# Two fused attention layers on 8 cores: the table that orders all engines' steps is replaced by another, without 18 of its 24 steps of filler products

## The chip, the cores and the metric

The kernel runs on all 8 cores of one Trainium2 chip, two batch elements of the input on each core, with no exchange between cores. The metric is the device time of one execution, in microseconds, of the slowest core.

## What is computed

The input is x, 16 batch elements of 512 rows by 128 features, all in f32. There are two layers, each of the form x = x + s * g on a normalized xn. Cut to what matters:

```python
xn = _layernorm(x)
s = L0_attn(xn)          # 16 heads of 64, one shared key/value head, a null key, causal, softmax, @ Wout
g = _silu(L0_ffn(xn))    # down(silu(gate(xn)) * up(xn)), 384 hidden
x = x + s * g
xn = _layernorm(x)
s = L1_attn(xn)          # 16 heads of 8, causal, softmax, @ W_proj + b_proj
g = _silu(L1_ffn(xn))    # 64 scalars, each through 16 relu units, @ Wout + bout
x = x + s * g
```

## The kernel before, in words

Each engine runs one fixed program. All five programs (SP, POOL, ACT, DVE, PE) are generated by a loop over the same list, `ORDER`, a table written out by hand as text (L107 to L163). A word of it is a step: its name, `@` and the batch element (0 or 1) and, behind a colon, the PSUM bank or banks (0 to 7) that it uses. An engine emits its part of a step where the step stands in the list and skips the steps that it has no part in. So the list is the order of every engine's queue. Bank numbers set who must have drained a bank before the next product may write it: `Flow` (L169) counts the uses of each bank, and `drained` and `filled` are the semaphores waited on.

The steps that matter here, as name, layer, group or head, part:

- `xt` transposes xn; `prep0.p` makes the queries of two heads as three products, `kv` the keys. `sm.0.h.u` are scores of head h, of which DVE takes the row maximum (L857), in three parts u; `mt.0.g` turns the maxima of four heads and SP sends them into the query tile by DMA; `st.0.h.u` are the scores again, transposed and with the maximum subtracted, of which ACT takes the exponent (L641); `av0` is probabilities times values, `den` the sums. `lt`, `rt`, `norm`, `out0` divide by the sums and project. `gate`, `up`, `down` are the feed-forward part.
- Layer 1 has the same steps for groups of four heads: `prep1.g`, `sm.1.g.u`, `mt.1.g`, `st.1.g.u` (exponents at L654), `av1.g`, then `tr`, `att`, `proj`. Its products use a quarter of the rows or of the columns of the array, four beside each other. `s1`, `ex.0` to `ex.7`, `con`, `ffo` are its feed-forward part.
- `warm.n.k` is a filler: n products of 128 rows by 128 columns by 512 moving elements into a bank that nobody reads (L1025 to L1030). 24 such steps hold 50 products.

Batch element 1 follows element 0 by about a third of the kernel, so layer 1 of element 0 lies beside layer 0 of element 1, and layer 1 of element 1 comes last with little beside it. Here "the first stage" is the program from its start to the first `st` step, "the body" from there to the end of `out0` of element 1 (42 to about 216 us on the slowest core), "the tail" what follows.

The filler of PE's program:

```python
                elif kind == "warm":

                    pe.wait_ge(wq_cut, 1)
                    pe.wait_ge(drained(stp), nth(i, stp))
                    for _ in range(stp[1]):
                        mm(bank(stp)[:], wq_lead[:, 0], wq_lead[:, 0:NB], start=True, stop=True)
```

Of the kernel before, what the change touches and what calls it, by code (L numbers as in the profile page):

```python
# [104 lines left out]


ORDER = steps("""  # L107
    ln.0@0 nx.0@0 cut.0@0 xt.0@0:0 cut.2@0 warm.3.0@0:1 prep0.0@0:0 warm.1.1@0:1 kv@0:2 prep0.1@0:0 vs@0:1 prep0.2@0:3
# [4 lines left out]
    st.0.1.1@0:6 st.0.0.2@0:4 st.0.1.2@0:7 sm.0.6.0@0:0 sm.0.6.1@0:6 sm.0.7.0@0:2 sm.0.7.1@0:4 st.0.2.0@0:7
    st.0.2.1@0:5 prep0.4@0:0 st.0.3.0@0:7 st.0.3.1@0:5 sm.0.6.2@0:2 sm.0.7.2@0:3 max.0.1@0 st.0.2.2@0:4 st.0.3.2@0:1
    av0.0.0@0:0 ln.0@1 mt.0.1@0:4 cut.3@0 av0.0.1@0 prep0.5@0:4 sm.0.8.0@0:1 warm.1.12@0:5 sm.0.9.0@0:3 sm.0.9.1@0:7
    sm.0.8.1@0:5 av0.1.0@0:6 sm.0.8.2@0:2 sm.0.9.2@0:0 av0.1.1@0 den.0@0:4 st.0.4.0@0:6 st.0.4.1@0:3 st.0.5.0@0:1
    st.0.5.1@0:7 st.0.4.2@0:6 st.0.5.2@0:5 sm.0.10.0@0:2 sm.0.10.1@0:7 st.0.6.0@0:0 sm.0.11.0@0:6 sm.0.11.1@0:5
    prep0.6@0:2 sm.0.10.2@0:0 st.0.6.1@0:1 st.0.7.0@0:7 st.0.7.1@0:6 av0.2.0@0:3 sm.0.11.2@0:0 max.0.2@0 st.0.6.2@0:1
    st.0.7.2@0:7 nx.0@1 mt.0.2@0:0 prep0.7@0:6 av0.2.1@0 xt.0@1:0 sm.0.12.0@0:7 sm.0.13.0@0:1 sm.0.13.1@0:2
    sm.0.12.1@0:6 av0.3.0@0:5 av0.3.1@0 sm.0.12.2@0:0 sm.0.13.2@0:3 den.1@0 st.0.8.0@0:1 st.0.9.0@0:5 st.0.8.1@0:2  # L120
    st.0.9.1@0:7 st.0.8.2@0:1 st.0.9.2@0:5 sm.0.14.0@0:3 st.0.10.0@0:7 sm.0.15.0@0:1 sm.0.15.1@0:2 sm.0.14.1@0:5
    st.0.11.0@0:3 st.0.10.1@0:7 prep0.0@1:1 sm.0.14.2@0:2 st.0.11.1@0:3 sm.0.15.2@0:7 av0.4.0@0:0 st.0.10.2@0:5
    st.0.11.2@0:2 max.0.3@0 mt.0.3@0:7 down@0:3 av0.5.0@0:7 av0.4.1@0 av0.5.1@0 den.2@0 st.0.12.0@0:2 st.0.13.0@0:0
    st.0.12.1@0:7 st.0.13.1@0:3 st.0.12.2@0:2 st.0.13.2@0:0 st.0.14.0@0:7 st.0.14.1@0:3 st.0.14.2@0:2 st.0.15.0@0:0
    st.0.15.1@0:7 st.0.15.2@0:3 gate.0@1:2 av0.6.0@0:7 prep0.1@1:3 prep0.2@1:0 kv@1:2 av0.6.1@0 av0.7.0@0:3 av0.7.1@0
    vs@1:7 sm.0.0.0@1:0 sm.0.1.0@1:3 sm.0.2.0@1:2 den.3@0 denc@0 sm.0.1.1@1:0 warm.2.14@0:7 lt@0:4 sm.0.2.1@1:7
    warm.1.16@0:0 sm.0.0.1@1:2 sm.0.0.2@1:0 sm.0.1.2@1:3 sm.0.2.2@1:1 warm.2.18@0:6 rt@0:4 warm.1.19@0:6 sm.0.3.0@1:5
    prep0.3@1:7 norm.0@0:4 norm.1@0:0 norm.2@0:6 up.0@1:1 sm.0.3.1@1:3 sm.0.3.2@1:2 gate.1@1:5 up.1@1:7 out0.0@0:4
    out0.1@0 out0.2@0 max.0.0@1 mt.0.0@1:2 norm.3@0:3 norm.4@0:1 norm.5@0:6 norm.6@0:0 gate.2@1:5 up.2@1:7 norm.7@0:2
    out0.3@0 out0.4@0 sm.0.4.0@1:0 sm.0.5.0@1:6 sm.0.6.0@1:1 sm.0.5.1@1:5 sm.0.4.1@1:3 sm.0.4.2@1:7 out0.5@0 out0.6@0  # L130
    st.0.0.0@1:6 st.0.0.1@1:0 sm.0.7.0@1:1 st.0.1.0@1:2 st.0.1.1@1:6 sm.0.6.1@1:0 st.0.0.2@1:5 st.0.1.2@1:2
    prep0.4@1:6 sm.0.7.1@1:1 sm.0.5.2@1:2 sm.0.6.2@1:5 sm.0.7.2@1:7 max.0.1@1 out0.7@0 st.0.2.0@1:6 st.0.3.0@1:1
    st.0.2.1@1:2 st.0.2.2@1:5 st.0.3.1@1:7 st.0.3.2@1:1 mt.0.1@1:2 prep0.5@1:6 sm.0.8.0@1:7 sm.0.8.1@1:1 ln.1@0 nx.1@0
    av0.0.0@1:4 av0.1.0@1:2 sm.0.9.0@1:7 sm.0.9.1@1:6 av0.0.1@1 av0.1.1@1 den.0@1:4 st.0.4.0@1:2 st.0.5.0@1:1
    sm.0.10.0@1:5 st.0.6.0@1:0 st.0.4.1@1:2 st.0.5.1@1:1 st.0.4.2@1:7 st.0.5.2@1:0 sm.0.11.0@1:2 sm.0.11.1@1:1
    sm.0.10.1@1:5 st.0.7.0@1:7 st.0.6.1@1:0 st.0.6.2@1:2 prep0.6@1:6 sm.0.8.2@1:0 sm.0.9.2@1:1 sm.0.10.2@1:7
    sm.0.11.2@1:2 xt.1@0:5 av0.2.0@1:3 max.0.2@1 st.0.7.1@1:6 st.0.7.2@1:0 av0.2.1@1 mt.0.2@1:0 prep1.0@0:56
    prep0.7@1:3 sm.0.12.0@1:0 sm.0.12.1@1:2 sm.0.12.2@1:7 s1@0:1 av0.3.0@1:5 av0.3.1@1 den.1@1 sm.1.0.0@0:5720
    st.0.8.0@1:1 st.0.8.1@1:3 st.0.9.0@1:5 st.0.9.1@1:6 st.0.8.2@1:1 st.0.9.2@1:2 st.0.10.0@1:5 sm.0.13.0@1:6 ex.0@0:1
    st.0.10.1@1:0 sm.0.14.0@1:2 sm.0.15.0@1:5 sm.0.13.1@1:3 sm.0.14.1@1:6 ex.1@0:1 sm.0.13.2@1:7 st.0.10.2@1:0  # L140
    st.0.11.0@1:2 st.0.11.1@1:5 st.0.11.2@1:1 ex.2@0:3 sm.0.14.2@1:2 sm.0.15.1@1:0 sm.0.15.2@1:5 max.0.3@1 av0.4.0@1:6
    av0.4.1@1 mt.0.3@1:5 sm.1.0.1@0:0327 prep1.1@0:65 av0.5.0@1:0 av0.5.1@1 den.2@1 v1@0:7 st.0.12.0@1:6 st.0.13.0@1:2
    st.0.12.1@1:0 st.0.13.1@1:3 st.0.12.2@1:6 st.0.13.2@1:2 sm.1.0.2@0:0735 ex.3@0:1 st.0.14.0@1:6 st.0.14.1@1:0
    st.0.14.2@1:7 sm.1.1.0@0:3165 st.0.15.0@1:0 st.0.15.1@1:7 st.0.15.2@1:3 mt.1.0@0:1 av0.6.0@1:2 sm.1.1.1@0:3516
    av0.6.1@1 av0.7.0@1:3 sm.1.1.2@0:2157 av0.7.1@1 st.1.0.0@0:2610 den.3@1 denc@1 st.1.0.1@0:6237 st.1.0.2@0:0154
    lt@1:2 prep1.2@0:70 down@1:5 rt@1:7 mt.1.1@0:2 con.0@0:4 ex.4@0:0 ex.5@0:1 norm.0@1:7 norm.1@1:5 norm.2@1:3
    norm.3@1:2 norm.4@1:4 ex.6@0:6 ex.7@0:7 out0.0@1:0 out0.1@1 norm.5@1:2 norm.6@1:7 norm.7@1:4 sm.1.2.0@0:6312
    out0.2@1 out0.3@1 sm.1.2.1@0:6475 out0.4@1 out0.5@1 out0.6@1 out0.7@1 con.1@0:5 av1.0.0@0:7 av1.0.1@0
    st.1.1.0@0:5046 ln.1@1 nx.1@1 st.1.1.1@0:7213 warm.2.21@0:0 sm.1.2.2@0:4506 xt.1@1:7 st.1.1.2@0:2451 mt.1.2@0:6
    prep1.3@0:02 prep1.0@1:16 s1@1:5 av1.1.0@0:0 av1.1.1@0 st.1.2.0@0:1274 sm.1.0.0@1:6031 ex.0@1:5 warm.3.24@0:2  # L150
    ex.1@1:7 sm.1.0.1@1:6402 st.1.2.1@0:3175 ex.2@1:3 ex.3@1:4 sm.1.0.2@1:7615 prep1.1@1:03 v1@1:4 mt.1.0@1:5
    st.1.2.2@0:1672 con.0@1:0 sm.1.1.0@1:3671 ex.4@1:4 ex.5@1:5 prep1.2@1:23 av1.2.0@0:6 av1.2.1@0 sm.1.1.1@1:2175
    st.1.0.0@1:3640 st.1.0.1@1:2316 sm.1.1.2@1:7405 ex.6@1:2 warm.1.27@0:3 ex.7@1:7 warm.1.1019@0:3 sm.1.2.0@1:4306
    warm.1.28@0:5 mt.1.1@1:2 st.1.0.2@1:1547 sm.1.3.0@0:0152 sm.1.3.1@0:4637 av1.0.0@1:0 av1.0.1@1 st.1.1.0@1:4251
    sm.1.2.1@1:0634 warm.1.30@0:7 st.1.1.1@1:5271 st.1.1.2@1:0652 sm.1.2.2@1:1743 warm.2.31@0:0 sm.1.3.2@0:6105
    ffo@0:7 mt.1.2@1:3 prep1.3@1:41 av1.1.0@1:0 mt.1.3@0:3 con.1@1:7 av1.1.1@1 sm.1.3.0@1:1347 warm.1.32@0:5
    st.1.2.0@1:0651 warm.1.33@0:3 sm.1.3.1@1:2043 st.1.2.1@1:5761 st.1.2.2@1:5207 sm.1.3.2@1:1463 ffo@1:5
# [1248 lines left out]
```

## Time and profile before

| what | value |
|---|---|
| median of 3 runs | 321.15 us (321.01 to 322.26) |
| profiled execution, span of the slowest core (4) | 319.3 us |
| spans of the 8 cores | 314.2 to 319.3 us |
| mean granted TensorE clock, slowest core | 0.953 |
| mean granted TensorE clock, core with the shortest span (1) | 0.978 |
| PE busy | 288.2 us (90%), 1992 matmuls |
| DVE / ACT / POOL busy | 214.3 / 179.9 / 101.8 us |

The span runs from the first to the last instruction of one core; the median stands 1.85 us above the profiled span. PE is TensorE's matmuls, PEld its weight loads. The granted clock is 1.00 at 2.4 GHz and 0.50 at 1.2 GHz. Busy time of PE includes the time in which a product still drains, so short waits between products don't show as idle.

### The profile page before, as it was taken

The page shows a single profiled execution, that of the slowest core. Times are in us where ns is not written, and L with a number is a line of the kernel's source. Part 1 is how long each engine was busy: PE and PEld are TensorE (multiplying, and loading weights), DVE is VectorE, ACT ScalarE, POOL GpSimd, SP SyncE. Part 2 cuts the span into 40 slices and gives each one's busy share as a digit, 9 for nine tenths or more (in the row PEclk, how much of TensorE's full clock was granted, in tenths as well). Part 3 has the DMA queues.
Part 4 walks back from the last instruction along what each step waited for, and adds up shares of the span by engine and source line. Part 5 has one row for each costly group of instructions (what it writes and reads, how often), then busy time and mean ns, then how long its engine had stood idle before and what let it go on. Part 6 is the DMA issues. An engine that isn't in the chain of part 4 may idle for free.

```text
span 319.3 us, 5896 instructions; the slowest of 8 cores (314.2 to 319.3 us)
## 1 busy us (share of the span) xinstructions
PE 288.2 (90%) x1992; PEld 191.5 (60%) x1992; DVE 214.3 (67%) x740; ACT 179.9 (56%) x363; POOL 101.8 (32%) x146
## 2 busy tenths in 40 slices
...
PEclk9999999999999999999999999999999757796998
...
GB/s 154 295 44 245 152 67 68 69 68 69 66 4 28 104 66 5 30 78 30 69 66 2 2 3 2 4 0 2 3 1 4 0 5 0 4 2 3 2 2 66
DMA packets 10717, 15.04 MB, mean 47 GB/s; under 512 B 1344, under 2 KB 5696, under 8 KB 10688
## 3 DMA queue, kind: packets, MB, share of 16 engines
...
q14 instruction: 13, 0.11, 0.1%
...
## 4 chain that ended last, share of the span: by engine, by line
PE 50%; ACT 9%; DVE 4%; issue 2%; DVEq 0%; ACTq 0%
ACT probs L654 7%; PE bank L1172 6%; PE bank L1226 5%; PE bank L1276 4%; PE bank L1118 4%; PE bank L1094 3%; PE bank L1119 3%; PE bank L1081 3%; PE bank L1134 3%; PE bank L1030 1%; PE bank L1245 1%; PE bank L990 1%; PE bank L1262 1%; PE bank L1253 1%; PE bank L1288 1%
## 5 line engine op out<-in xcount | busy, mean ns | idle before, releaser
L857 DVE CUSTOM_DVE_ANT_0 bank<-bank,res,s_null 128x512 f32<-128x512 f32 (+3 forms) x128 | 62.6, 556 | 6.8 <-PE bank L1081 6.3
L857 DVE CUSTOM_DVE_ANT_0 bank<-bank,res 128x512 f32<-128x512 f32 (+3 forms) x128 | 58.5, 526 | 11.9 <-PE bank L1094 11.5
L641 ACT ACTIVATE probs<-bank 128x384 f32<-128x384 f32 (+1 forms) x96 | 43.9, 533 | 18.7 <-PE bank L1119 18.3
L654 ACT ACTIVATE probs<-bank 128x384 f32<-128x384 f32 (+1 forms) x96 | 42.4, 550 | 10.2 <-PE bank L1134 10.2
L1118 PE MATMUL bank<-q_two,k_lead 128*128 128x256 f32 (+2 forms) x128 | 41.1, 338 | 0.1
L479 POOL TENSOR_SCALAR_AFFINE_SELECT probs<-probs 128x256 f32<-128x256 f32 x64 | 24.8, 416 | 47.5 <-ACT probs L641 47.3
L1172 PE MATMUL bank<-probs,v 128*64 128x384 f32 (+3 forms) x256 | 39.3, 441 | 0.0
L1119 PE MATMUL bank<-q_max,k_rest 128*128 128x256 f32 (+2 forms) x128 | 39.0, 324 | 0.0
L547 ACT ACTIVATE o<-bank 128x512 f32<-128x512 f32 x24 | 14.2, 597 | 36.0 <-PE bank L1276 22.2
L493 POOL TENSOR_TENSOR key_sum<-key_sum,probs 128x512 f32<-128x512 f32 (+1 forms) x32 | 32.2, 1005 | 2.5
L493 POOL TENSOR_TENSOR key_sum<-probs 128x768 f32<-128x768 f32 x16 | 30.2, 1889 | 1.7
L1081 PE MATMUL bank<-k_lead,q_two 128*128 128x256 f32 (+2 forms) x128 | 28.7, 333 | 0.5 <-DMA q_two<-q_rest 0.3
L1172 PEld LDWEIGHTS bank<-probs,v 128*64 128x64 f32 x256 | 16.0, 136 | 21.0 <-issue 19.4
L1118 PEld LDWEIGHTS bank<-q_two,k_lead 128*128 128x128 f32 x128 | 24.1, 188 | 6.4 <-issue 3.2
L857 DVE DVE_READ_ACCUMULATOR2_ANT rowmax<- 128x1 f32 x192 | 27.4, 142 | 0.0
L1119 PEld LDWEIGHTS bank<-q_max,k_rest 128*128 128x128 f32 x128 | 24.1, 189 | 1.4
L1081 PEld LDWEIGHTS bank<-k_lead,q_two 128*128 128x128 f32 x128 | 20.8, 188 | 5.7 <-DVE rowmax L857 1.2
L1030 PE MATMUL bank<-wq_lead 128*128 128x512 f32 x50 | 18.9, 464 | 4.4 <-DVEq L737 2.8
L547 ACT ACTIVATE q_two<-q_max 64x512 fp32r<-64x512 f32 x32 | 20.1, 629 | 0.7
L1226 PE MATMUL bank<-wout,o 128*128 128x128 f32 x128 | 16.6, 276 | 0.0
L822 DVE TENSOR_TENSOR q_rest<-bank,q_max 128x512 fp32r<-128x512 f32 x16 | 11.0, 691 | 7.5 <-ACT q_max L547 7.3
L1015 PE MATMUL bank<-res,xn_b 128*128 128x128 f32 x16 | 3.0, 315 | 14.5 <-DVE xn_b L792 14.4
...
## 6 DMA issues: line engine op xcount, KB each, us to landing
...
x_b<-x_dram SPq DMA_DIRECT2D x2, 256.0 KB, 11.6
...
q_max<-max_t SPq DMA_DIRECT2D x32, 4.0 KB
```

What stands on the lines that cost most here:

```text
L479: last = nc.gpsimd.affine_select(pr[:, j], pr[:, j], [[0, 2], [1, P]], ALU.is_ge, 0.0, base=0, channel_multiplier=-1)
L493: nc.gpsimd.tensor_tensor(total[:, :, 384 - wide:384], (pr[:, :, P:T] if n == 0 else total[:, :, 384 - wide:384]), pr[:, :, at:at + wide], ...
L547: return nc.scalar.activation(out, in_, ACT.Copy)
L641: nc.scalar.activation(probs0[:, h % GH, a:b], ps[:, 0:b - a], ACT.Exp, scale=float(D0) ** -0.5).then_inc(drained(stp), 1)
L654: nc.scalar.activation(probs1[i][:, j, a:b], ps[:, 0:b - a], ACT.Exp, scale=float(D1) ** -0.5).then_inc(drained(name), 1)
L857: last = v.tensor_tensor_reduce(ps[:, at:at + w], ps[:, at:at + w], R("maskq")[:, T - w:T], 1.0, s_null[:, h, qb:qb + 1] if layer == 0 els ...
L1030: mm(bank(stp)[:], wq_lead[:, 0], wq_lead[:, 0:NB], start=True, stop=True)
L1081: last = mm(ps[:, at:at + w], q_two[:, slot(h), P * qb:P * qb + P], k_lead[:, 0:w], start=True, stop=True)
L1118: mm(ps[:, o], k_lead[:, ks], queries(q_two[:, slot(h)], qs), start=True, stop=False)
L1119: last = mm(ps[:, o], k_rest[:, h % 2, ks], queries(q_max[:, slot(h)], qs), start=False, stop=True)
L1172: last = mm(ps[D0 * c:D0 * c + D0, P * kb:T], v0[:, kb, :], pr, start=kb == 0, stop=kb == 2, skip_group_check=True)
L1226: last = mm(ps[:, c], o0[:, p, c], wout[:, p, :], start=p == 0 and n == 0, stop=False, skip_group_check=True)
```

## The change

The words of `ORDER` stand in another order, with other bank numbers. 461 words are left of 479: all steps that compute something are there, once each, and the six `warm` steps of the first stage (24 products). The 18 `warm` steps behind it, with 26 products (7 in the body, 19 in the tail), are gone. Nothing else in the file differs; since the table is two lines shorter, a line n of before is line n-2 after. The table's first lines, of 57 and 55:

```diff
 ORDER = steps("""
-    ln.0@0 nx.0@0 cut.0@0 xt.0@0:0 cut.2@0 warm.3.0@0:1 prep0.0@0:0 warm.1.1@0:1 kv@0:2 prep0.1@0:0 vs@0:1 prep0.2@0:3
-    warm.3.3@0:2 sm.0.0.0@0:0 sm.0.0.1@0:2 sm.0.1.0@0:1 sm.0.1.1@0:3 warm.8.5@0:4 sm.0.2.0@0:1 sm.0.2.1@0:4
...
+    ln.0@0 nx.0@0 cut.0@0 xt.0@0:7 cut.2@0 prep0.0@0:5 warm.8.5@0:0 kv@0:7 prep0.1@0:2 prep0.2@0:5 warm.1.1@0:2 vs@0:6
+    warm.1.6@0:2 sm.0.0.0@0:3 sm.0.1.0@0:5 warm.3.3@0:4 sm.0.1.1@0:6 warm.3.0@0:4 sm.0.0.1@0:4 sm.0.1.2@0:5
...
```

**First stage, PE.** From `xt` of element 0. L1030 (L1028 after) is the filler, L1050 to L1055 (L1048 to L1053) the three products of `prep0`, L1022 (L1020) is `kv`, L1039 (L1037) is `vs`. Before:

```order
L1030 MATMUL bank<-wq_lead 128x512 x3
L1050 MATMUL bank<-x_lead_b,wq_lead 128x512
L1051 MATMUL bank<-x_lead_b,wq_rest 128x512
L1055 MATMUL bank<-x_rest_b,wq_lead 128x512
L1030 MATMUL bank<-wq_lead 128x512
L1022 MATMUL bank<-xf_b,res 128x512
L1050 MATMUL bank<-x_lead_b,wq_lead 128x512
```

and after:

```order
L1048 MATMUL bank<-x_lead_b,wq_lead 128x512
L1049 MATMUL bank<-x_lead_b,wq_rest 128x512
L1053 MATMUL bank<-x_rest_b,wq_lead 128x512
L1028 MATMUL bank<-wq_lead 128x512 x8
L1020 MATMUL bank<-xf_b,res 128x512
L1048 MATMUL bank<-x_lead_b,wq_lead 128x512
```

Four filler products stood ahead of `kv`, three of them ahead of `prep0.0`; now none stands ahead of `prep0.0` and eight between it and `kv`.

**Body, PE, between the sums and their reciprocals.** `lt` (L1202, L1200 after) hands the sums to DVE, `rt` (L1209, L1207) takes their reciprocals back; L1081 (L1079) is `sm.0`, L990 to L992 (L988 to L990) is `gate` or `up`. Before:

```order
L1202 MATMUL bank<-res,den_s 128x128 x4
L1081 MATMUL bank<-k_lead,q_two 128x256
L1081 MATMUL bank<-k_lead,q_two 128x384
L1030 MATMUL bank<-wq_lead 128x512
L1081 MATMUL bank<-k_lead,q_two 128x256
L1081 MATMUL bank<-k_lead,q_two 128x384
L1081 MATMUL bank<-k_lead,q_two 128x256 x3
L1030 MATMUL bank<-wq_lead 128x512 x2
L1209 MATMUL bank<-res,rt_in 128x128 x4
```

and after:

```order
L1200 MATMUL bank<-res,den_s 128x128 x4
L1048 MATMUL bank<-x_lead_b,wq_lead 128x512
L1049 MATMUL bank<-x_lead_b,wq_rest 128x512
L1053 MATMUL bank<-x_rest_b,wq_lead 128x512
L988 MATMUL bank<-x_lead_b,wgu_lead 128x512
L989 MATMUL bank<-x_lead_b,wgu_rest 128x512
L990 MATMUL bank<-x_rest_b,wgu_lead 128x512
L1079 MATMUL bank<-k_lead,q_two 128x512
L1079 MATMUL bank<-k_lead,q_two 128x256
L1079 MATMUL bank<-k_lead,q_two 128x384
L1207 MATMUL bank<-res,rt_in 128x128 x4
```

Three filler products and five score parts stood between the two; now a `prep0`, an `up` and two score parts of element 1 do.

**Tail, PE, around the maxima of group 1 of element 1.** L1245 (L1243 after) is `ex`, L1106 (L1104) is `mt.1.1`, L1094 (L1092) is `sm.1`, L1000 and L1134 (L998, L1132) are `st.1`. Before:

```order
L1094 MATMUL bank<-q_max,q_two 128x256 x4
L1245 MATMUL bank<-q_two,spread 128x512
L1030 MATMUL bank<-wq_lead 128x512
L1245 MATMUL bank<-q_two,spread 128x512
L1030 MATMUL bank<-wq_lead 128x512
L1094 MATMUL bank<-q_max,q_two 128x512 x4
L1030 MATMUL bank<-wq_lead 128x512
L1106 MATMUL bank<-res,key_sum 16x128
L1000 MATMUL bank<-ident_b,maskk_b 128x2x128 x4
```

and after:

```order
L1092 MATMUL bank<-q_max,q_two 128x256 x4
L1243 MATMUL bank<-q_two,spread 128x512
L1092 MATMUL bank<-q_max,q_two 128x512 x4
L1104 MATMUL bank<-res,key_sum 16x128
L1243 MATMUL bank<-q_two,spread 128x512
L998 MATMUL bank<-ident_b,maskk_b 128x2x128 x4
```

The three fillers are gone and one `ex` product stands a step later; `ex.7`, `con.1` and `ffo` are likewise set later in the tail.

## Rows read from the trace of the kernel before

**Rows 1.** The page, second part: granted clock in 40 slices, slowest core (4)
```profile
PEclk9999999999999999999999999999999757796998
```

**Rows 2.** Windows of core 4: us, busy time and instructions by engine, granted clock
```profile
110.00:217.00 107.00, 105.82 (x733) 77.09 (x733) 80.85 (x284) 58.98 (x119) 45.08 (x65) 1.00 0.09 27
...
235.00:260.00 25.00, 23.04 (x158) 13.07 (x156) 20.79 (x80) 18.50 (x37) 0.00 (x0) 0.84 0.01 2
260.00:295.00 35.00, 32.09 (x235) 16.66 (x233) 23.35 (x96) 17.91 (x40) 0.00 (x0) 0.73 0.01 3
```

**Rows 3.** Timeline of PE, core 4, body: fillers, what follows, and `rt`
```profile
108.55 0.62 PE L1030 MATMUL bank<-wq_lead 128*128 128x512 f32 x2
109.00 0.63 PE L1202 MATMUL bank<-res,den_s 128*128 128x128 f32 x4
...
111.30 0.62 PE L1030 MATMUL bank<-wq_lead 128*128 128x512 f32 x2
111.99 0.63 PE L1209 MATMUL bank<-res,rt_in 128*128 128x128 f32 x4
```

**Rows 4.** Timeline of DVE, core 4: the last operation that `rt` waits for
```profile
111.53 0.25 DVE L908 TENSOR_TENSOR rt_in<-bank,p_null 128x64 f32<-128x64 f32 x1
```

**Rows 5.** The chain that ended last, 200 to 320 us, shares by line; fillers on it
```profile
by line: ACT probs L654 15.7%; PE bank L1276 11.6%; PE bank L1094 6.6%; PE bank L1134 6.5%; PE bank L1226 6.3%; issue 3.9%; PE bank L1030 3.5%; PE bank L1262 3.4%; PE bank L1253 3.3%; PE bank L1288 3.3%; PE bank L1000 3.0%; PE bank L1245 2.
...
312.93 0.70 PE bank L1030 x3
```

**Rows 6.** Timeline of PE, core 4, tail: one filler at half clock and its successor
```profile
253.89 0.63 PE L1030 MATMUL bank<-wq_lead 128*128 128x512 f32 x1
254.31 0.63 PE L1245 MATMUL bank<-q_two,spread 128*128 128x512 f32 x1
```

**Rows 7.** Core 4 (span 319.3): first `st` product, last `proj` step, clock over 200:305
```profile
42.08 0.39 PE L1118 MATMUL bank<-q_two,k_lead 128*128 128x512 f32 x1
313.62 0.50 PE L1303 MATMUL bank<-bp_two,ones_two 128*128 128x512 f32 x1
200.00:305.00 105.00, 98.10 (x762) 57.36 (x760) 70.48 (x253) 63.97 (x132) 1.87 (x3) 0.87 0.01 2
```

**Rows 8.** The same of core 1 (span 314.2)
```profile
40.46 0.40 PE L1118 MATMUL bank<-q_two,k_lead 128*128 128x512 f32 x1
308.52 0.50 PE L1303 MATMUL bank<-bp_two,ones_two 128*128 128x512 f32 x1
200.00:305.00 105.00, 96.61 (x798) 56.87 (x797) 72.23 (x270) 63.99 (x132) 1.87 (x3) 0.93 0.01 2
```

**Rows 9.** Core 4 ahead of the clock's first fall: PE's timeline, then one window of 1 us
```profile
249.72 0.38 PE L997 MATMUL bank<-ident_b,maskk_b 128*128 128x128 bf16 x4 [0.32 <-DVE q_max L832]
251.22 0.28 PE L997 MATMUL bank<-ident_b,maskk_b 128*128 128x128 bf16 x2 [0.49 <-ACT probs L654]
252.00:253.00 1.00, 1.00 (x8) 0.79 (x8) 0.78 (x5) 1.00 (x4) 0.00 (x0) 0.50 0.00 0
```

**Rows 10.** Windows of core 0, around `xt` of element 1, and of core 2, around `ex`
```profile
220.00:230.00 10.00, 9.31 (x57) 6.10 (x53) 5.15 (x21) 8.01 (x18) 1.88 (x3) 0.83 0.01 2
235.00:245.00 10.00, 9.25 (x53) 6.10 (x54) 7.52 (x32) 6.89 (x15) 0.00 (x0) 0.83 0.01 2
```

**Rows 11.** Timeline of core 4, first stage: filler, `kv`, its copy, DVE's first maximum
```profile
21.01 0.63 PE L1030 MATMUL bank<-wq_lead 128*128 128x512 f32 x1
21.44 1.89 PE L1022 MATMUL bank<-xf_b,res 128*128 128x512 f32 x2
...
23.37 0.60 ACT L547 ACTIVATE k_lead<-bank 128x512 fp32r<-128x512 f32 x1 [0.22 <-PE bank L1022]
...
27.22 0.75 DVE L857 CUSTOM_DVE_ANT_0 bank<-bank,res,s_null 128x512 f32<-128x512 f32 x1
...
30.72 0.76 DVE L857 CUSTOM_DVE_ANT_0 bank<-bank,res,s_null 128x512 f32<-128x512 f32 x1 [0.41 <-PE bank L1081]
```

**Rows 12.** SP's queue, core 4: one transfer's issue
```profile
23.28 0.59 SPq L409 DMA_DIRECT2D q_two<-q_rest  x1
```

More of the change, by code:

```diff
@@ L113 @@
[L113 to L157, printed above, removed]
```

57 lines of the change are left out of this document (50 added, 7 removed).

## Prediction

> **What bounds the kernel now.** I read the page first: the granted clock reads 9 tenths or more in the first 31 of 40 slices (8 us each), then 7, 5, 7, 7, 9, 6, 9, 9, 8 [rows 1]. So there are two regimes. The windows show them. From 110 to 217 us PE is busy 105.82 of 107 us at full clock while DVE has 80.85 and ACT 58.98 [rows 2]: PE sets the pace, and each product taken out of it can be time saved, unless it stood in a wait. In the tail, 235 to 295 us, PE still reads 92% busy, but at a clock of 0.84 and 0.73, and no other engine is full either (DVE 83% and 67%, ACT 74% and 51%) [rows 2]. There the kernel is a chain that goes from one engine to the next. The chain of waits says so: of its last 120 us no line has more than 15.7%, and the fillers (L1030) have 3.5% [rows 5].
>
> **What half a clock costs.** The eight cores run the same program with the clock falling at different times, so they price it. From the first `st` product to the last `proj` step core 4 takes 313.62 - 42.08 = 271.54 us [rows 7] and core 1 takes 308.52 - 40.46 = 268.06 us [rows 8]. Between 200 and 305 us core 4 is granted 0.87, which is (1 - 0.87) x 2 x 105 = 27.3 us at half clock, and core 1 is granted 0.93, 14.7 us. So 12.6 us more at half clock cost 3.48 us, 0.28 us for each. PE has waits that take in the rest. What comes before a fall [rows 9]: around 250 us PE does `st` and `sm` products of layer 1, a quarter of the array each, with idle pieces of 0.32 and 0.49 us between them, and at 252 us the clock is 0.50.
>
> **The change, part by part.** The sum is made against the profiled span, 319.3 us, of the slowest core; the median of the runs stands 1.85 us above it.
>
> 1. *Seven fillers of the body go.* Two stand start to start with what follows at 109.00 - 108.55 = 0.45 us [rows 3], so 0.23 each, 1.6 for seven at the least. Not all is gained: the pair at 111.30 stands ahead of `rt`, which starts at 111.99, after DVE's last operation for it at 111.53 to 111.78 [rows 3, 4]. That wait stays, though the new order puts a `prep0` and an `up` there, work that is then not to be done later. Bounds 0 and -2.4 (if each took what one of the pair ahead of `rt` did, 0.69 / 2); I take **-1.2**, nearer to the upper end as PE bounds this stretch.
>
> 2. *Nineteen fillers of the tail go.* A filler costs 0.23 us at full clock and 0.42 at half (254.31 - 253.89) [rows 6], so PE gets back between 4.4 and 8.0 us. Of that only what was on the chain counts: 3.5% of 120 us = 4.2 us [rows 5]. The last 0.70 of it, three fillers ahead of the last `proj`, gives nothing, since that step waits for ACT's copy of `att` in any case. Bounds 0 and -8.0; I take **-3.5**, the chain's share.
>
> 3. *The first stage.* Four filler products stood ahead of `kv`; now eight do. At 21.44 - 21.01 = 0.43 us each [rows 11] `kv` comes 4 x 0.43 = 1.7 us later. Behind it wait ACT's copy, which had waited only 0.22 us for PE, and DVE's first row maximum at 27.22, behind two `q_rest` steps now instead of one. Against that, `prep0.0` starts 3 x 0.43 = 1.3 us earlier and so does its transfer. DVE had 0.41 us of idle before its seventh maximum [rows 11] to take some in. Bounds 0 and +1.7; I take **+0.9**, the middle, as nothing in the trace favours an end.
>
> 4. *Steps and banks moved.* The real steps are the same, so their durations are; what can change is who waits. SP's queue differs in one place: `prep0.5` of element 1 now stands ahead of `mt.0.1`, so the maxima's transfers go out behind three others, 3 x 0.59 = 1.8 us later [rows 12]. Before `st.0.4` needs them PE has two pairs of `av0` and `den.0` of element 1 to do. Those hide it, 0; if that cover were gone, +1.8. POOL's queue has two maxima steps a place or two elsewhere, and POOL is not near its limit. The other moves I cost at 0 with bounds -2 and +2.
>
> 5. *The clock without the fillers.* This is what I am least sure of. On cores 0 and 2 the clock fell once each at places where two and three fillers stood a microsecond or two before (0.83 over 10 us, which is 3.4 us at half clock, at 220 to 230 and at 235 to 245) [rows 10]; core 4 kept its clock there. Without fillers I expect the slowest core to fall at both, 6.8 us, and to stay down some 5 us longer between 250 and 275, where six fillers go and `ex` products, which fill the whole array too, are spread over their places. That is 12 us x 0.28 = **+3.4**. Bounds: 0 (the moved products hold the clock as the fillers did) and 78 - 27.3 = 51 us more, all of 217 to 295 at half clock, +14.
>
> Sum: -1.2 - 3.5 + 0.9 + 0 + 3.4 = -0.4 us, so a span of 318.9 and a median of **320.8 us**.
>
> A rule of the skill speaks against the change. The Trainium skill, "TensorE: Matmul & The Clock Gate", section "A second HAM failure mode: psum-queue depth-cycling", says that short idle times between groups of products, if frequent, are enough to make the clock swing between its two levels. The trace agrees, with idle pieces of 0.32 and 0.49 us before a fall [rows 9]; it makes item 5 a cost, and its size above comes from the cores.
>
> **The rivals.**
>
> *Faster: real products do the fillers' work.* The new order puts a `prep0` and an `up` before `rt`, and spreads `ex`, `v1`, `con.1` and `ffo` in the tail. If those hold the clock where fillers did, item 5 is 0 and the time is 320.8 - 3.4 = 317.4 us; with item 3 at 0 too, 316.5. For it: an `ex` product (L1245) has the size of a filler [rows 6], and core 1 held 0.93 [rows 8]. Against it: 19 fillers go and only some five such products come into the gaps. By the page just named, section "Why this matters for your kernels", only long idle gaps cost the clock, and this kernel would have none in its tail. The trace disagrees, since idle pieces under half a microsecond came before the fall.
>
> *Slower: the clock stays down through the tail.* Place: from `st.1.0` to `mt.1.3` of element 1. `sm` and `st` of layer 1 use a quarter of the array, and at half clock they take longer, so that little else is left between them to bring the clock up. If the slowest core spends 30 us more at half clock than now, not 12, item 5 is 30 x 0.28 = 8.4 and the time 320.8 + 5.0 = 325.8 us. It decides where item 5 passes 5.4 us, some 19 us more at half clock. For it: on core 4 the slices from 255 to 279 us already read 5, 7 and 7 with fillers inside [rows 1]. Against it: `av1`, `prep1` and `con` are dense and come every few microseconds.
>
> That the change does not do what it says is excluded: PE's order holds 24 filler products and all other ones.
>
> **How the numbers follow.** Within 0.5% of 321.15 (about what a measurement of this kernel can tell from no change) is 319.5 to 322.8 us. My forecast has 0.38, the faster rival 0.33, the slower 0.29; each lies in one class, so the chances of faster, same and slower are these. The range goes from the faster rival with a first stage at no cost (316.5, less 0.5 for item 4) to the slower rival: 316.0 to 326.0 us. The far bounds (item 5 at 14, item 2 at 0) are left out, with less than 2 in 10.
>
> **What would show it.** In the profile of the changed kernel: L1028 with 24 matmuls; `kv` of the slowest core some 1.7 us later and the first row maximum 0.5 to 1.5 us later; the stretch from `st.0.0` to the end of `out0` of element 1 shorter by 1 to 2 us at clock 1.00; in the tail a lower clock on every core, near 0.81 from 200 to 305 us on the slowest (27.3 + 12 = 39.3 us at half clock), and a chain without the filler's 4.2 us. Wrong would be: a clock in the tail as before (then the faster rival holds), a clock of 0.73 (the slower one), a fall of the clock in the body, or a new wait of several microseconds in the body, which I have nowhere.

## The result and the profile after

The changed kernel is slower: the ratio of its time to that of the kernel before, on the same chip, is 1.0139, with a 95% interval from 1.0107 to 1.0172. The kernel before stood at 321.19 us in these runs, so that is 4.5 us more. Two runs of the changed kernel were 326.16 and 324.98 us; two others (337.24 and 339.14) were disturbed on one die and are left out of the ratio. I had forecast 320.8 us and a range of 316.0 to 326.0. The time that the ratio gives, 325.7, is still inside, but I had the change as 0.4 us the other way.

The page of the changed kernel, profiled on its slowest core (0), answers to [rows 1]:

```profile
span 324.4 us, 5834 instructions; the slowest of 8 cores (318.1 to 324.4 us)
...
PE 283.9 (87%) x1966; PEld 190.8 (59%) x1966; DVE 218.0 (67%) x740; ACT 182.9 (56%) x363; POOL 101.0 (31%) x146
...
PEclk9999999989999999999999999999596967787999
```

26 matmuls are gone, as they should be, and PE is busy 283.9 us, not 288.2. But PE's share fell from 90% to 87%: it waits more. DVE is busy 3.7 us longer with the same 740 instructions. And the clock row has an 8 in the ninth slice, 65 to 73 us, where before it read 9 throughout the body. The windows of core 0 show the place; the last two rows answer to [rows 2] and [rows 7]:

```profile
65.00:70.00 5.00, 3.11 (x19) 2.56 (x18) 5.00 (x10) 4.11 (x8) 4.76 (x6) 1.00 0.01 2
70.00:75.00 5.00, 4.13 (x19) 2.64 (x21) 3.34 (x15) 0.58 (x2) 0.69 (x4) 0.66 0.16 38
...
110.00:217.00 107.00, 103.97 (x730) 76.16 (x730) 81.54 (x278) 63.39 (x124) 46.36 (x67) 1.00 0.11 32
...
200.00:305.00 105.00, 95.11 (x717) 56.36 (x721) 71.78 (x257) 63.26 (x129) 1.87 (x3) 0.84 0.01 2
```

The same two windows of core 4 of the kernel before:

```profile
65.00:70.00 5.00, 5.00 (x32) 3.03 (x32) 3.85 (x16) 4.75 (x12) 4.49 (x9) 1.00 0.36 105
70.00:75.00 5.00, 5.00 (x43) 2.89 (x40) 2.79 (x7) 3.28 (x6) 3.84 (x3) 1.00 0.25 59
```

From 65 to 70 us PE was busy for all 5.00 us; now it has 3.11, with DVE full, and in the next window the clock is at 0.66, that is, for two thirds of it at the lower of its two levels. PE's timeline of core 0 has the wait (in brackets: idle before, and who ended it):

```profile
67.83 0.27 PE L1079 MATMUL bank<-k_lead,q_two 128*128 128x256 f32 x1
70.87 2.18 PE L1170 MATMUL bank<-probs,v 128*64 128x512 f32 x8 [2.76 <-DVE rowmax L855]
```

`av0` (L1170) waits 2.76 us for a row maximum, since its bank is the one that this maximum must drain first. DVE's timeline says why it is late:

```profile
65.14 0.76 DVE L855 CUSTOM_DVE_ANT_0 bank<-bank,res,s_null 128x512 f32<-128x512 f32 x1
...
65.81 4.05 DVE L790 TENSOR_SCALAR xn_b<-x_b,mv,rstd 128x128 f32<-128x128 f32 x4
69.78 0.61 DVE L855 CUSTOM_DVE_ANT_0 bank<-bank,res,s_null 128x384 f32<-128x384 f32 x1
```

The four operations that normalize element 1 (`nx.0`, which makes `xn_b`) take 4.05 us. In the kernel before they took 1.32:

```profile
67.97 1.32 DVE L792 TENSOR_SCALAR xn_b<-x_b,mv,rstd 128x128 f32<-128x128 f32 x4
```

Their inputs, shapes and code are the same. What differs is what POOL does beside them. POOL's timeline of core 0 in the changed kernel, then of core 4 before:

```profile
65.41 1.84 POOL L491 TENSOR_TENSOR key_sum<-probs 128x768 f32<-128x768 f32 x1
67.33 2.08 POOL L491 TENSOR_TENSOR key_sum<-key_sum,probs 128x512 f32<-128x512 f32 x2
69.37 0.76 POOL L477 TENSOR_SCALAR_AFFINE_SELECT probs<-probs 128x256 f32<-128x256 f32 x2
```

```profile
63.63 1.85 POOL L493 TENSOR_TENSOR key_sum<-probs 128x768 f32<-128x768 f32 x1
65.56 2.10 POOL L493 TENSOR_TENSOR key_sum<-key_sum,probs 128x512 f32<-128x512 f32 x2
67.94 0.76 POOL L479 TENSOR_SCALAR_AFFINE_SELECT probs<-probs 128x256 f32<-128x256 f32 x2 [0.27 <-ACT probs L641]
```

Before, POOL's three additions for heads 4 and 5 ended at 67.66 and `xn_b` began at 67.97. In the new table `nx.0@1` stands ahead of `st.0.7.0`, where it had stood behind `st.0.7.2`, and `xn_b` begins 0.40 us after the first addition. It takes 4.04 to 4.07 us on all eight cores, and PE's wait is 2.75 to 2.79. Here are the four operations of `xn_b` on core 0 one by one, then what POOL does beside the last three (the first addition, from 65.41, stands above):

```profile
65.81 1.53 DVE L790 TENSOR_SCALAR xn_b<-x_b,mv,rstd 128x128 f32<-128x128 f32 x1
67.26 1.43 DVE L790 TENSOR_SCALAR xn_b<-x_b,mv,rstd 128x128 f32<-128x128 f32 x1
68.61 0.88 DVE L790 TENSOR_SCALAR xn_b<-x_b,mv,rstd 128x128 f32<-128x128 f32 x1
69.42 0.44 DVE L790 TENSOR_SCALAR xn_b<-x_b,mv,rstd 128x128 f32<-128x128 f32 x1
```

```profile
67.33 1.28 POOL L491 TENSOR_TENSOR key_sum<-key_sum,probs 128x512 f32<-128x512 f32 x1
68.69 0.72 POOL L491 TENSOR_TENSOR key_sum<-key_sum,probs 128x256 f32<-128x256 f32 x1
69.37 0.40 POOL L477 TENSOR_SCALAR_AFFINE_SELECT probs<-probs 128x256 f32<-128x256 f32 x1
```

With POOL idle each takes 0.34 us. Here each ends 0.08 to 0.09 us behind POOL's operation beside it: at 67.34 behind 67.25, 68.69 behind 68.61, 69.49 behind 69.41 and 69.86 behind 69.77. One operation of DVE gets through for each of POOL's, and the profile shows its wait as busy time of DVE. I read this as: an `xn_b` is held until POOL's operation has ended. The Trainium skill, "SBUF — State Buffer", section "Who interferes with whom", has the rule for it: GpSimd's only pair of SBUF ports is VectorE's second pair, `tensor_scalar` is among the operations that can take both, and whoever issues first holds the pair for the whole instruction. By that rule the operations wait out each addition, and the trace agrees, with 4.05 us against 1.32.

The rest of DVE's work at this place isn't held. In the kernel before, on core 4, a row maximum and a `q_rest` lie beside additions of POOL (63.63 to 65.48 and 65.56 to 66.84):

```profile
64.86 0.62 DVE L857 CUSTOM_DVE_ANT_0 bank<-bank,res,s_null 128x384 f32<-128x384 f32 x1
65.67 0.69 DVE L822 TENSOR_TENSOR q_rest<-bank,q_max 128x512 fp32r<-128x512 f32 x1
```

Over its eight cores these two forms have medians of 0.62 and 0.69 us beside additions and the same with POOL idle. Both read a PSUM bank, while `xn_b` goes from SBUF to SBUF. That alone doesn't tell them apart, as DVE's `stats`, from SBUF to SBUF too, take 0.28 us in either case.

Where all the time went is read from the start of the same PE steps in each kernel. Each figure is the median over the eight cores in the profiled execution, in us; the last column is the time at half clock between 200 and 315 us. The last eight rows are kernels of the experiments.

| kernel | start to `st.0.0` | to `den.0` | to `mt.0.3` | to `rt` | to the last `out0` of element 1 | whole body | tail | half clock |
|---|---|---|---|---|---|---|---|---|
| before | 26.7 | 16.2 | 26.5 | 27.5 | 103.2 | 173.3 | 97.0 | 17.1 |
| after | 28.0 | 16.6 | 33.1 | 25.6 | 102.0 | 177.2 | 97.4 | 32.4 |
| late_xn | 26.1 | 16.5 | 29.9 | 25.6 | 102.0 | 173.9 | 96.6 | 29.7 |
| early_xn | 26.2 | 16.2 | 29.4 | 27.5 | 103.2 | 176.2 | 96.7 | 17.1 |
| before_nofill | 25.8 | 16.2 | 26.7 | 27.5 | 103.2 | 173.5 | 99.5 | 32.4 |
| after_fill | 27.5 | 16.6 | 33.8 | 25.6 | 101.9 | 177.6 | 100.3 | 27.3 |
| pool_waits | 26.4 | 16.6 | 30.1 | 25.6 | 101.9 | 174.1 | 97.3 | 30.7 |
| early_wait | 26.4 | 16.2 | 27.9 | 27.5 | 103.2 | 174.7 | 96.9 | 18.8 |
| tail_after | 26.2 | 16.2 | 26.7 | 27.5 | 103.2 | 173.5 | 97.7 | 32.4 |
| mid_fix | 27.1 | 16.2 | 26.9 | 27.5 | 103.0 | 173.4 | 97.6 | 32.4 |

(`den.0` and `mt.0.3` are those of element 0, the start is PE's first matmul, and the tail ends at the last `proj`.) The body is 3.9 us longer, 6.6 of it between `den.0` and `mt.0.3`; of those the new order gives 1.9 back by `rt` and 1.2 behind it, as it does more real work early. The tail is the same to 0.4 us, though it has 15 us more at half clock. The first column scatters from core to core, by 1.1 us in late_xn and by 5.4 in tail_after.

### The profile page after: what moved, and what is told of

Read it like the earlier page. It is cut to its first block, busy times and chain, and to the rows that moved or that the text cites. A ratio compares the mean times of both kernels' runs of the same rounds, so it can differ in the third digit from the quotient of the medians.

```text
span 324.4 us, 5834 instructions; the slowest of 8 cores (318.1 to 324.4 us)
## 1 busy us (share of the span) xinstructions
PE 283.9 (87%) x1966; PEld 190.8 (59%) x1966; DVE 218.0 (67%) x740; ACT 182.9 (56%) x363; POOL 101.0 (31%) x146
## 3 DMA queue, kind: packets, MB, share of 16 engines
q10 hardware_dynamic: 1616, 2.28, 2.6%
## 4 chain that ended last, share of the span: by engine, by line
PE 66%; DVE 15%; ACT 6%; DMA 5%; issue 5%; SPq 1%; POOL 0%; DVEq 0%; ACTq 0%; PEldq 0%; POOLq 0%
PE bank L1170 8%; PE bank L1116 6%; PE bank L1117 6%; PE bank L1079 5%; DVE bank L855 5%; PE bank L1224 4%; PE bank L1274 4%; DMA probs<-stg_dram 4%; PE bank L1092 3%; ACT probs L652 3%; PE bank L988 2%; PE bank L990 2%; PE bank L989 2%; PE bank L1132 2%; PE bank L1028 2%
## 5 line engine op out<-in xcount | busy, mean ns | idle before, releaser
L855 DVE CUSTOM_DVE_ANT_0 bank<-bank,res,s_null 128x512 f32<-128x512 f32 (+3 forms) x128 | 64.1, 554 | 10.6 <-PE bank L1079 9.4
L639 ACT ACTIVATE probs<-bank 128x512 f32<-128x512 f32 (+1 forms) x96 | 46.1, 530 | 19.6 <-PE bank L1117 19.0
L652 ACT ACTIVATE probs<-bank 128x384 f32<-128x384 f32 (+1 forms) x96 | 42.1, 543 | 9.4 <-PE bank L1132 9.2
L1170 PE MATMUL bank<-probs,v 128*64 128x384 f32 (+3 forms) x256 | 38.7, 446 | 2.8 <-DVE rowmax L855 2.8
L491 POOL TENSOR_TENSOR key_sum<-key_sum,probs 128x512 f32<-128x512 f32 (+1 forms) x32 | 33.4, 1042 | 2.5
L1079 PE MATMUL bank<-k_lead,q_two 128*128 128x256 f32 (+2 forms) x128 | 31.9, 335 | 1.0 <-DVE rowmax L855 0.6
L1170 PEld LDWEIGHTS bank<-probs,v 128*64 128x64 f32 x256 | 16.5, 138 | 23.2 <-issue 19.2
L491 POOL TENSOR_TENSOR key_sum<-probs 128x768 f32<-128x768 f32 x16 | 29.4, 1834 | 1.7
L855 DVE DVE_READ_ACCUMULATOR2_ANT rowmax<- 128x1 f32 x192 | 27.1, 141 | 0.0
L545 ACT ACTIVATE o<-bank 128x512 f32<-128x512 f32 x24 | 14.0, 596 | 22.6 <-PE bank L1274 16.2
L1079 PEld LDWEIGHTS bank<-k_lead,q_two 128*128 128x128 f32 x128 | 21.6, 188 | 6.5 <-issue 3.0
L545 ACT ACTIVATE q_max<-bank 128x512 fp32r<-128x512 f32 (+1 forms) x20 | 10.6, 530 | 11.1 <-PE bank L1053 9.6
L1224 PEld LDWEIGHTS bank<-wout,o 128*128 128x128 f32 x128 | 16.1, 191 | 1.2 <-issue 0.4
L466 POOL TENSOR_TENSOR rstd<-var_e,half_neg 128x4 f32<-128x4 f32 x4 | 4.1, 1018 | 39.6 <-DVE var_e L783 39.6
```

The source lines that it names most:

```text
L491: nc.gpsimd.tensor_tensor(total[:, :, 384 - wide:384], (pr[:, :, P:T] if n == 0 else total[:, :, 384 - wide:384]), pr[:, :, at:at + wide], ...
L545: return nc.scalar.activation(out, in_, ACT.Copy)
L639: nc.scalar.activation(probs0[:, h % GH, a:b], ps[:, 0:b - a], ACT.Exp, scale=float(D0) ** -0.5).then_inc(drained(stp), 1)
L652: nc.scalar.activation(probs1[i][:, j, a:b], ps[:, 0:b - a], ACT.Exp, scale=float(D1) ** -0.5).then_inc(drained(name), 1)
L855: last = v.tensor_tensor_reduce(ps[:, at:at + w], ps[:, at:at + w], R("maskq")[:, T - w:T], 1.0, s_null[:, h, qb:qb + 1] if layer == 0 els ...
L1079: last = mm(ps[:, at:at + w], q_two[:, slot(h), P * qb:P * qb + P], k_lead[:, 0:w], start=True, stop=True)
```

## The experiments

Theory A: the collision of `xn_b` with POOL's additions makes the loss. Rivals: the missing fillers make it (B below), or the early place of `nx.0` in DVE's order by itself, whatever POOL does.

**late_xn.** The changed kernel with `nx.0@1` behind `st.0.7.2` and `xt.0@1` behind `av0.2.1`, about where before had them.

```diff
- ... st.0.6.1@0:5 nx.0@1 st.0.7.0@0:0 ... st.0.7.2@0:5 xt.0@1:2 mt.0.2@0:3 av0.2.1@0 ...
+ ... st.0.6.1@0:5 st.0.7.0@0:0 ... st.0.7.2@0:5 nx.0@1 mt.0.2@0:3 av0.2.1@0 xt.0@1:2 ...
```

> The changed kernel with two steps set back: nx.0 of element 1 (DVE's four xn_b operations) behind st.0.7.2, and its xt.0 behind av0.2.1, as before the change. Theory A (the four operations meet POOL's two-input additions and stand still for them: 4.05 us where they took 1.32): they take about 1.3 us again, the body is 3 to 4 us shorter than in the changed kernel, ratio to the kernel before 1.000 to 1.006. Theory B (the loss comes from the missing fillers and the clock): no difference from the changed kernel, ratio 1.011 to 1.017. Theory C (the early DVE cut of the late weights, cut.3, ahead of av0.0 is what hurts): also no difference.

Measured: 1.0030 [1.0003, 1.0057]. Two words moved take back 1.1% of the 1.4%. Theory C falls too: `cut.3` stands where the changed kernel has it. DVE and POOL of core 5:

```profile
70.61 1.21 DVE L790 TENSOR_SCALAR xn_b<-x_b,mv,rstd 128x128 f32<-128x128 f32 x4
```

```profile
68.07 2.10 POOL L491 TENSOR_TENSOR key_sum<-key_sum,probs 128x512 f32<-128x512 f32 x2
70.12 0.76 POOL L477 TENSOR_SCALAR_AFFINE_SELECT probs<-probs 128x256 f32<-128x256 f32 x2
```

The additions end at 70.17, `xn_b` begins at 70.61 and takes 1.21. It loses only 0.1 us, as POOL's selections beside it are about as short as its own operations (two in 0.76 us).

**early_xn.** The reverse: the kernel before, fillers and all, with only `nx.0@1` moved up.

```diff
- ... sm.0.11.0@0:6 sm.0.11.1@0:5 ... st.0.7.2@0:7 nx.0@1 mt.0.2@0:0 ...
+ ... sm.0.11.0@0:6 nx.0@1 sm.0.11.1@0:5 ... st.0.7.2@0:7 mt.0.2@0:0 ...
```

> The kernel before, with one step moved: nx.0 of element 1 stands behind sm.0.11.0 of element 0, where POOL is in its additions, as in the changed kernel. All fillers stay. Theory A: the four xn_b operations take about 4 us instead of 1.3, the row maxima behind them come 2 to 3 us late, ratio to before 1.005 to 1.010. Theory B and C: ratio 0.998 to 1.002.

Measured: 1.0080 [1.0050, 1.0109]. One word makes the tuned kernel 0.8% slower. `xn_b` took 2.88 us on core 5. Its PE shows the wait, and a window the clock:

```profile
70.40 0.39 PE L1081 MATMUL bank<-k_lead,q_two 128*128 128x256 f32 x1 [2.62 <-DVE rowmax L857]
```

```profile
70.00:75.00 5.00, 4.60 (x21) 3.21 (x21) 1.60 (x6) 2.36 (x6) 2.26 (x5) 0.66 0.36 105
```

The clock fell on three cores of eight. They took 30.4 to 30.6 us from `den.0` to `mt.0.3`, the five others 29.2 to 29.4. In the changed kernel it fell on six cores (33.0 to 33.2 us) and not on two (31.9 and 32.0). So a fall, 3.4 us at half clock each time, costs 1.1 to 1.2 us here, and the wait has its price without it.

**before_nofill.** The kernel before without the 18 filler steps, nothing else moved.

```diff
- ... sm.0.8.0@0:1 warm.1.12@0:5 sm.0.9.0@0:3 ...
+ ... sm.0.8.0@0:1 sm.0.9.0@0:3 ...
```

> The kernel before with the 18 later filler steps (26 products) left out and nothing moved. Theory A: little is lost or won, the body 1 to 1.5 us shorter, the tail 0 to 2 us longer at a clock lower by 0.03 to 0.06, ratio 0.997 to 1.004. Theory B: most of the change's loss is here, ratio 1.010 or more.

Measured: 1.0072 [1.0043, 1.0102], between the two theories. The body is 173.5 us, as with fillers (173.3): taking its seven fillers out gained nothing. Where the pair stood ahead of `rt`, PE now waits 1.11 us (core 4):

```profile
112.51 0.63 PE L1206 MATMUL bank<-res,rt_in 128*128 128x128 f32 x4 [1.11 <-DVEq L907]
```

The tail is 2.5 us longer, and half clock went from 17.1 to 32.4 us. By the price of [rows 7, 8] these 15.3 us cost 4.3, so the nineteen fillers gave back 1.8. That split is an estimate: a line through the eight cores' tails has a slope of 0.21 us for each us at half clock in the kernel before and of 0.44 here, which makes it 3.2 to 6.7 for the clock and 0.7 to 4.2 for the fillers. Only the 2.5 is measured. Core 0 from 200 to 305 us:

```profile
200.00:305.00 105.00, 95.11 (x720) 56.36 (x718) 69.60 (x245) 61.03 (x123) 1.86 (x3) 0.82 0.01 2
```

**after_fill.** The changed kernel with the 18 steps put back behind the PE steps that they had followed, on the bank untouched for longest.

```diff
+ ... warm.1.12@0 ... warm.2.14@0 ... warm.3.41@0 ...
```

> The changed kernel with the 18 filler steps put back, each behind the PE step that it stood behind before the change. Theory A: the wait at xn_b stays (4 us), ratio 1.010 to 1.018. Theory B: ratio 1.000 to 1.004, and the clock between 200 and 305 us on the slowest core back near 0.87.

Measured: 1.0197 [1.0149, 1.0245], somewhat above both. The body stays as in the changed kernel (177.6 us), so the missing fillers are not its cause. The tail got 2.9 us longer although the clock is better (27.3 us at half clock, not 32.4). I chose places and banks, so this says only that fillers don't help this order where the old one had them.

**pool_waits.** The test of the mechanism: the changed kernel with its order untouched, and one more wait. POOL's additions for heads 4 and 5 of element 0 start behind `xn_b`.

```diff
                 pool.wait_ge(selected, count(i, selected, h + 1))
+                if i == 0 and h == 5:
+                    pool.wait_ge(xn_made[0], count(1, xn_made[0], 1))
```

> The changed kernel, its order untouched, with one wait more: POOL's three additions for heads 4 and 5 of element 0 start only when the four xn_b operations of element 1 are done. Theory A (POOL's two-input additions hold up DVE's xn_b): xn_b takes 1.2 to 1.4 us at the same place in DVE's order instead of 4.05, POOL's additions start 1.2 to 1.5 us later than they did, PE no longer waits 2.8 us for a row maximum behind it, the clock stays at 0.95 or above from 65 to 80 us, and the ratio to the kernel before is 1.000 to 1.006 (late_xn had 1.003). Theory B (the place of xn_b in DVE's order costs the time, with whatever POOL does): xn_b still takes 3 us or more, or the row maxima are late all the same, and the ratio stays at 1.010 or above.

Measured: 1.0009 [0.9986, 1.0033]. A wait added makes the changed kernel 1.3% faster, and level with the kernel before. DVE and POOL of core 0:

```profile
65.92 1.11 DVE L792 TENSOR_SCALAR xn_b<-x_b,mv,rstd 128x128 f32<-128x128 f32 x4
```

```profile
67.18 1.85 POOL L493 TENSOR_TENSOR key_sum<-probs 128x768 f32<-128x768 f32 x1 [1.74 <-DVE xn_b L792]
69.11 2.09 POOL L493 TENSOR_TENSOR key_sum<-key_sum,probs 128x512 f32<-128x512 f32 x2
```

```profile
65.00:80.00 15.00, 14.02 (x95) 9.02 (x94) 10.25 (x40) 9.79 (x20) 9.92 (x14) 1.00 0.25 71
```

`xn_b` takes 1.11 us at the place where it took 4.05, PE's wait of 2.76 us is gone, and the clock holds 1.00 from 65 to 80 us. POOL starts 1.8 us late, and PE pays a little for it: `av0` now waits 0.86 us for POOL's selection.

```profile
73.02 0.65 PE L1172 MATMUL bank<-probs,v 128*64 128x512 f32 x2 [0.86 <-POOL probs L477]
```

The stretch from `den.0` to `mt.0.3` falls from 33.1 to 30.1 us: 1.9 by the wait (the two cores without a fall had 31.9 and 32.0) and 1.1 by the clock. That shows the cause. The place alone isn't it. By the ratios the wait is worth 4.2 us, by the body 3.1; the rest lies in the first column (28.0 and 26.4 us), where the two kernels have the same order and cores scatter by more than that.

**one_input.** Is it that the additions have two inputs? The changed kernel with each of those three additions replaced by two copies of the same shape (these sums are left out).

```diff
+                    if i == 0 and h == 5:
+                        for m in range(2):
...
+                            last = nc.gpsimd.tensor_copy(total[:, :, 384 - wide:384], pr[:, :, at:at + wide])
```

> The changed kernel in which each of POOL's three additions for heads 4 and 5 of element 0 is replaced by two copies of the same output shape, one after the other (one input each, so these sums of probabilities are left out and take the copied values). Theory A1 (only an operation of POOL that reads two inputs holds xn_b up): xn_b takes 1.2 to 1.8 us and the clock does not fall at 70 us. Theory A2 (any operation of POOL on SBUF does): xn_b takes as long as POOL's copies last, 2.5 us or more. Theory B as in pool_waits: no change, 3 us or more and a late row maximum even where xn_b ends early.

Measured once: 322.11 us. POOL, DVE and the chain of waits of core 0:

```profile
62.49 4.00 POOL L496 COPY key_sum<-probs 128x768 f32<-128x768 f32 x6
```

```profile
62.90 2.74 DVE L798 TENSOR_SCALAR xn_b<-x_b,mv,rstd 128x128 f32<-128x128 f32 x4
```

```profile
63.32 0.88 DVE xn_b L798
64.20 0.35 DVE xn_b L798
64.89 0.76 DVE xn_b L798
```

Theory A1 falls: copies hold DVE up as well. The six copies last 4.00 us, as the additions did, but a single one lasts 0.40 to 0.83 us, not 1.84. `xn_b` is done 0.85 us before the copies are, as gaps between POOL's operations come sooner. So what DVE pays looks to be set by the length of POOL's single operations, one of them for each `xn_b`. PE still waited up to 1.47 us, the clock held behind that on all eight cores, and the body was 174.9 us.

**early_wait.** The wait of pool_waits in early_xn.

```diff
+                if i == 0 and h == 5:
+                    pool.wait_ge(xn_made[0], count(1, xn_made[0], 1))
```

> early_xn (the kernel before with nx.0 of element 1 as early as in the changed kernel, ratio 1.008) with the wait of pool_waits: POOL's additions for heads 4 and 5 of element 0 start behind xn_b. Theory A (the collision is the whole price of the early place): xn_b 1.1 to 1.4 us where early_xn had 2.6 to 2.9, the stretch from den.0 to mt.0.3 of element 0 back from 29.4 us to 26.5 to 27.2, ratio 0.998 to 1.003. Theory B (the early place itself puts the row maxima late): xn_b short, but that stretch 28.5 us or more and a ratio of 1.005 or above.

Measured: 1.0036 [1.0011, 1.0062], where early_xn had 1.0080. `xn_b` and the longest wait of PE, core 5:

```profile
63.06 1.12 DVE L794 TENSOR_SCALAR xn_b<-x_b,mv,rstd 128x128 f32<-128x128 f32 x4
```

```profile
66.10 0.38 PE L1083 MATMUL bank<-k_lead,q_two 128*128 128x256 f32 x1 [0.84 <-DVE rowmax L859]
```

The stretch is 27.9 us, between the bounds of the two theories. Of the 2.9 us that the early word cost, the collision is 1.5; the other 1.4 are its place: 1.1 us of DVE's work ahead of row maxima that PE waits for. In the order of before both count, in the new order the place costs little (30.1 against late_xn's 29.9).

**after_head_before.** The changed kernel with the first stage in the order of before (four fillers ahead of `kv`).

```diff
- ... xt.0@0:7 cut.2@0 prep0.0@0:5 warm.8.5@0:0 kv@0:7 ...
+ ... xt.0@0:0 cut.2@0 warm.3.0@0:1 prep0.0@0:0 warm.1.1@0:1 kv@0:2 ...
```

> The changed kernel with the first stage (everything ahead of st.0.0.0 of element 0) in the order of before, so four fillers ahead of kv and not eight. If the first stage of the new order costs what I forecast (+0.9 us) or somewhat more: 0.8 to 1.6 us less than the changed kernel, ratio to the kernel before 1.009 to 1.012 against the changed kernel's 1.014. If it costs nothing because the end of the body takes the delay in: 1.013 to 1.015. xn_b takes 4 us as in the changed kernel either way.

Measured: 1.0168 [1.0145, 1.0191]. No gain; the intervals touch, so a loss isn't shown either. The first stage of the new order costs nothing that this measures.

**tail_after.** The kernel before up to the last `out0` of element 1, then the new order without fillers.

```diff
- ... out0.7@1 con.1@0:5 av1.0.0@0:7 av1.0.1@0 st.1.1.0@0:5046 ln.1@1 nx.1@1 st.1.1.1@0:7213 warm.2.21@0:0 ...
+ ... out0.7@1 con.1@0:5 ln.1@1 av1.0.0@0:3 av1.0.1@0 nx.1@1 st.1.1.0@0:5172 st.1.1.1@0:0456 ...
```

> The kernel before, with its fillers, up to the last out0 of element 1 (con.1 included), and from av1.0.0 of element 0 on the new order, without fillers. No xn_b of the body is moved. In the four kernels timed so far the new tail took 97.4 and 96.6 us (after, late_xn) against 97.0 before. If the tail of the new order stands on its own: that stretch 96.5 to 97.5 us, ratio 0.997 to 1.002. If the fillers of the body or the old order ahead of it matter to it (rival: what the tail of the changed kernel lost by the missing fillers comes back only because its body was ordered anew): 98.5 us or more and a ratio of 1.004 or above.

Measured: 1.0012 [0.9987, 1.0038], tail 97.7 us against before_nofill's 99.5, at the same 32.4 us of half clock. So without fillers the new order of the tail is worth 1.8 us, somewhat less than the 2.5 that the fillers were worth in the old one.

**mid_after and mid_only.** The order of before up to `rt`, then the new order from there; mid_only goes back to the old tail with its fillers behind the last `out0`.

```diff
- ... warm.2.18@0:6 rt@0:4 warm.1.19@0:6 sm.0.3.0@1:5 prep0.3@1:7 norm.0@0:4 ...
+ ... warm.2.18@0:6 up.0@1:3 sm.0.3.0@1:4 rt@0:1 prep0.3@1:6 norm.0@0:4 ...
```

> The order of before up to rt of element 0 (its fillers up to there kept, xn_b at its late place), and from rt on the changed kernel's order, without fillers. It keeps the 1.2 us that all kernels of the new order had less from rt to the last out0 of element 1 (102.0 against 103.2 us) and leaves the collision out. If those 1.2 us are a gain of the order: that stretch 101.8 to 102.3, tail 97 to 98, ratio 0.995 to 0.999. Rival: they only repay work that the new order had done ahead of rt; then the stretch is 103 us or more and the ratio 1.000 to 1.004.

> As mid_after up to the last out0 of element 1, and from av1.0.0 of element 0 on the order of before with its fillers. If the new order's stretch from rt on is a gain by itself and the fillers are worth as much in the old tail as the new order is in the new one: ratio 0.994 to 0.999, tail 96.5 to 97.5 us. If the old tail needs what stood ahead of it: 98.5 us or more and 1.000 to 1.004.

Measured: 1.0076 [1.0047, 1.0105] and 1.0289 [1.0255, 1.0324]. Neither did what I expected, and in both my splice made a wait of its own. PE of core 1 in mid_after, and its windows:

```profile
114.39 0.79 PE L988 MATMUL bank<-x_lead_b,wgu_lead 128*128 128x512 f32 x1 [2.78 <-DVE rowmax L855]
```

```profile
110.00:115.00 5.00, 2.19 (x10) 1.64 (x11) 4.33 (x21) 0.00 (x0) 0.00 (x0) 0.85 0.00 2
115.00:120.00 5.00, 5.00 (x15) 3.54 (x14) 2.16 (x5) 2.41 (x5) 0.00 (x0) 0.50 0.00 0
```

`up.0` now stood ahead of `rt` on bank 3, which held scores whose row maximum was due 2.78 us later. `mt.0.3` to `rt` took 32.0 us instead of 27.5, and the clock fell behind the wait as it does in the changed kernel. mid_only has the same wait and a tail of 101.9 us, though its half clock is only 20.5 us. I didn't take that tail apart.

**mid_fix.** mid_after with that place mended.

> mid_after with the place mended at which it lost its time: the order of before now runs on to the gate.1 of element 1 behind rt, so up.0 of element 1 stands behind rt again, on the bank that it had before (in mid_after it stood ahead of rt on a bank whose row maximum was due, and PE waited 2.78 us, then fell to half clock). From gate.1 on the changed kernel's order, without fillers. Theory A (that one wait was what mid_after lost): mt.0.3 to rt of element 0 27.2 to 27.8 us instead of 32.0, no fall of the clock in the body, ratio 0.996 to 1.002. Rival (the new order from rt on gives nothing of its own, it repaid what it had done earlier): rt to the last out0 of element 1 103 us or more, and a ratio of 1.002 to 1.005.

Measured: 1.0024 [0.9995, 1.0053]. `mt.0.3` to `rt` is back at 27.5 us, so the one wait was what mid_after lost. But `rt` to the last `out0` takes 103.0 us: the 1.2 us that the new order seemed to save there only repaid work done earlier. No kernel here is faster than before; pool_waits, tail_after and mid_fix are level with it.

## Why the prediction was wrong, step by step

1. *Seven fillers of the body, -1.2.* Measured 0: before_nofill's body is 173.5 us against 173.3. PE busy for 105.82 of 107 us at full clock [rows 2] had let me say that each product taken out counts; but the pair ahead of `rt` filled a wait whose end DVE sets [rows 3, 4], and without it PE stands 1.11 us there. For the other five only the sum is shown.
2. *Nineteen fillers of the tail, -3.5,* and 5. *their clock, +3.4.* The sum, -0.1, is near the +0.4 of the changed kernel's tail, but by other terms. In the old order the same removal costs +2.5: half clock rose by 15.3 us (I had 12) at a price of 4.3, and the fillers gave back 1.8, about half the chain's share; how the +2.5 divides between these two is an estimate (before_nofill). What took 2 us back is the new order of the tail, which I had at 0. On the slowest core the granted clock is 0.84 from 200 to 305 us, 33.6 us at half clock; I had written 0.81 and 39.3.
3. *The first stage, +0.9.* The `kv` of the slowest core came 1.0 us later than before, the first row maximum 1.9 later, against the 1.7 and the 0.5 to 1.5 that I gave (core 0 against core 4):

```profile
22.43 1.48 PE L1020 MATMUL bank<-xf_b,res 128*128 128x512 f32 x2
```

```profile
29.10 0.76 DVE L855 CUSTOM_DVE_ANT_0 bank<-bank,res,s_null 128x512 f32<-128x512 f32 x1 [0.22 <-DVE s_null L812]
```

   The median start of `st.0.0` is 1.3 us later. But kernels with either first stage have 25.8 to 28.4 us there (late_xn, with the new one, 26.1), and going back to the old one brought no gain. So no run shows a cost for this term. I leave it at 0 to 1 us.
4. *Steps and banks moved, 0, with bounds of -2 and +2.* **This is the step that failed.** The move of one DVE step cost +3.0 us in the body by the collision (33.1 to 30.1 us in pool_waits), beyond my bound. I had looked at SP's queue and at POOL's, and found POOL "not near its limit". That was the wrong question: POOL is off the path, but what counts is what runs on DVE at the same time. The trace of before did hold the sign of it: `xn_b` there began 0.3 us behind POOL's last addition, with nothing that made it so, and its first two operations, beside POOL's selections, took 0.45 and 0.44 us, the other two 0.34. The words "a new wait of several microseconds in the body, which I have nowhere" name what came, and so does "a fall of the clock in the body".

The rivals: *real products do the fillers' work* is wrong, as the clock did fall (half clock 17.1 to 32.4 us). *The clock stays down through the tail* has nearly the right time, 325.8 against a ratio that gives 325.7, and the wrong place: the tail is longer by 0.4 us. A forecast by it would have been right by accident.

Added up against the runs: collision +3.0, the rest of the body +0.8, tail +0.4, first stage 0 to 1, together 4.2 to 5.2 us, measured 4.5 (3.4 to 5.5 by the interval). The 0.8 (pool_waits 174.1, late_xn 173.9, before 173.3) I haven't split.
